# A graph network kernel: the edge rows are gathered and scanned outside the gates of the GRU steps

## The chip, the cores and the metric

One core of one Trainium2 chip runs the whole kernel as one program. The metric is the device time of one execution in microseconds (us), as the median of several runs; less is better. The engines are TensorE (PE in the profile), VectorE (DVE), ScalarE (ACT), GpSimd (POOL) and SyncE (SP). Each has its own queue of instructions, in order, and they meet in semaphores. DMAs are issued by SP, ACT and POOL.

## The reference

A graph of 6250 nodes with 64 features and 200000 edges goes through four layers, each added to its input. What matters here is the first and the last:

```python
def step(feat, _):                                    # layer 0, four steps
    transformed = einsum('nd,khd->knh', feat, W) + b[:, None, :]
    msgs = transformed[etypes, src]                   # 200000 edges
    a = segment_sum(msgs, dst, num_segments=num_nodes)
    return gru_cell(a, feat, w_ih, w_hh, b_ih, b_hh)  # the gates: two sigmoids, one tanh
...
seg_sum = segment_sum(edge_attr, row, num_segments=N) # layer 3: 32 attributes of each edge
seg_max = segment_max(edge_attr, row, num_segments=N) # summed and maximised by source node
```

Layer 1 is an attention over the same edges, layer 2 a plain sum of messages. Neither they nor the perceptron at the end are touched by the change.

## The kernel before

The edges are never walked one by one in the layers. A first stage sorts them and scatters their counts into matrices of bytes in DRAM (`mat_d`: 49 blocks of 128 source nodes times 4 edge types, each 128 x 6272; and 7 pieces `ext_d` for edges that collide). The sum over the edges is then a matrix product of messages with these pieces.

Layer 0 has four such steps. Step 0 reads every piece whole. Steps 1, 2 and 3 (`for st in range(1, STEPS)`) take the pieces in two halves of 3136 columns, so that a step has MPS = 406 turns, called ticks here: HALF_AT = 203 for each half. At each tick one half piece is widened from bytes to fp32r into one of five buffers `full` and contracted by seven matmuls (line 864). DVE widens the ticks with `m % 5 in (1, 3)` in two casts (lines 1475 and 1476), ACT the other three of five (line 1022), both four ticks ahead of the contraction (`LEAD`). At the end of every step come the gates (`gates`, `grown`): for seven groups of 448 columns PE multiplies (line 890), ACT takes sigmoids and tanh (lines 1104, 1112), and DVE combines them (lines 1611 to 1622) and increments `s_h` once a group, so that `s_h` is 7 after the gates of step 0, 14 after those of step 1 and 21 after those of step 2. The next step needs these features.

Beside steps 1 to 3 runs work for layer 3. The 200000 edge attributes, in sorted order, are cut in 32 slabs (NS) of 49 columns; a column is one row of 32 floats in each of 128 partitions.

- POOL gathers a slab by 49 indirect DMAs (line 672), one for each column. It has three slab buffers (SLABS = 3): before slab n it waits until slab n - 3 has been stored (`s_wr`). Six gathers are in flight at most (`s_at`, FETCHES = 6). Before slab 0 it waits for the sums and masks of the blocks up to the last but one. Ahead of the even slabs 2 to 16 it also fetches values for a fix-up of colliding edges (line 658), and ahead of the odd slabs 3 to 17 it scatters them back (lines 662 and 664) once DVE has done `fixed(j)`, which follows the scan of slab n - 2.
- DVE scans a slab by 64 scan instructions (lines 1563 and 1565), four at a tick on every second tick, LUMPS = 16 portions; the first portion waits for all 49 gathers to land (line 1558 is the first instruction behind that wait, output `keep`).
- ACT issues the store of the scanned slab (`stored`, line 1081).

`slab_turns` on line 213 writes this order out: at which tick the 16 portions of each slab come (`SCANS`) and after which tick it is stored (`STORES`). It works from a supposed 78 us per slab, 850 us per step and 1.97 us per tick. A tick number is counted from the start of step 1; those of a step run before its gates, so that a slab whose portions go beyond tick 405 is scanned partly before and partly after the gates. This gives these first ticks: step 1: slabs 0 to 10 at 6, 46, 85, 125, 164, 204, 244, 283, 323, 362, 402; step 2: slabs 11 to 20 at 30, 64, 98, 132, 169, 208, 248, 287, 327, 367; step 3: slabs 21 to 31 at 2, 36, 70, 104, 138, 173, 212, 252, 291, 331, 371. A slab's last portion is 30 ticks behind its first.

One more piece of work sits in POOL's queue: seven gathers `TRe<-two_d` in each of steps 1 to 3 (`gathered(st)`, line 613), for the messages of the colliding edges. `GATHERED` on line 231 says between which slab columns they are issued. DVE waits for them at EXTRA_TICK = 195 (`message_extra`, lines 1457 and 1459), then PE contracts those pieces at the end of each half.

After the gates of step 3 the layers 1 to 3 follow, behind a barrier of all engines. POOL's last work ahead of it is a memset and 16 small operations (lines 677 to 681).

Of the kernel before, what the change touches and what calls it, by code (L numbers as in the profile page):

```python
# [47 lines left out]
NG = HQ // GW  # L48
# [10 lines left out]
NS = EC // SLAB  # L59
# [80 lines left out]
MPS = len(PIECES) // (STEPS - 1)  # L140
# [65 lines left out]
LUMPS = 2 * FA // LUMP  # L206


SLABS = 3
SLAB_US, STEP_US, TICK_US, LATE_US = 78, 850, 1.97, 13  # L210


def slab_turns():

    scans, stores, free = {}, {}, 2
    for n in range(NS):
        st, rest = divmod(max(LATE_US + SLAB_US * n, 0), STEP_US)
        i = int(rest / TICK_US)  # L220
        first = max(MPS * st + i if i < MPS else MPS * (st + 1) + 2, free)
        for k in range(LUMPS):
            scans[first + 2 * k] = (n, k)
        free = first + 2 * LUMPS + 2
        stores[free - 1] = n
    return scans, stores


SCANS, STORES = slab_turns()
assert len(SCANS) == NS * LUMPS and max(STORES) < MPS * (STEPS - 1)  # L230
GATHERED = {(6, 0): 1, (16, 15): 2, (27, 0): 3}


def node_rows(tile, rows):
# [65 lines left out]
def build(nc, x, src, dst, attr, etype, W0, b0, wih, whh, bih, bhh, W1g, a1, u3, W13, b13, W23, b23, out):  # L300
# [31 lines left out]
    def sb(st, name, shape, dt=F32):  # L332
        return st.enter_context(nc.sbuf_tensor(f"{name}_{next(made)}", shape, dt))
# [37 lines left out]
    with top:  # L371
# [40 lines left out]
        with Phase() as ph:  # L412
# [69 lines left out]
            first = sb(ph, "first", [P, 1])  # L482
# [96 lines left out]
            def _(pool):  # L579
# [24 lines left out]
                def gathered(st):  # L604
                    if st == 0:
                        pool.wait_ge(s_ext, 32)
                        for k in range(3):
                            pool.wait_ge(s_td[k], 16 * ((NB + 2 - k) // 3))
                    else:
                        for p in (NB - 1, NB - 2):  # L610
                            pool.wait_ge(s_ts[p % 2], 16 * stores_of(st, p))
                    for g in range(NX):
                        pool.indirect_dma_start(te[:, g, :] if st == 0 else TRe[:, g, :], None, msg_d if st == 0 else two_d,
                                                bass.IndirectOffsetOnAxis(exT[:, g:g + 1], 0)).then_inc(s_te, 16)
# [23 lines left out]
                for k in range(2):  # L638
                    pool.wait_ge(s_cso[k], 16 * (NB - 1) * NQ // 2)
                for n in range(NS):  # L640
                    if n == 1:
                        pool.wait_ge(s_us, PPS - 5)
                        pool.wait_ge(s_base, NB)
                    if n == 2:
                        pool.wait_ge(s_csm, NB * NQ)
                        pool.wait_ge(s_mk, NB * NQ)
                        pool.wait_ge(s_bo, 16 * NB)
                        for k in range(2):
                            pool.wait_ge(s_cso[k], 16 * NB * NQ // 2)
                            pool.wait_ge(s_mko[k], 16 * NB * NQ // 2)  # L650
                    if n >= SLABS:
                        pool.wait_ge(s_wr[n % SLABS], 16 * (n // SLABS))
                    j, part = divmod(n - 2, 2)
                    if 0 <= j < NSG:
                        if part == 0:
                            if j:
                                pool.wait_ge(s_cw, 32 * j)
                            pool.indirect_dma_start(e1["now"][:, :], None, csum_d,
                                                    bass.IndirectOffsetOnAxis(i8["at"][:, j:j + 1], 0)).then_inc(s_cg, 16)
                        else:  # L660
                            pool.wait_ge(s_cv, j + 1)
                            pool.indirect_dma_start(csum_d, bass.IndirectOffsetOnAxis(i1["to"][:, :], 0),
                                                    e1["now"][:, :], None).then_inc(s_cw, 16)
                            pool.indirect_dma_start(edge_d, bass.IndirectOffsetOnAxis(i1["to"][:, :], 0),
                                                    one8[:, :], None).then_inc(s_cw, 16)
                    for c in range(SLAB):
                        at = n * SLAB + c
                        if (n, c) in GATHERED:
                            gathered(GATHERED[n, c])
                        if at >= FETCHES:  # L670
                            pool.wait_ge(s_at[at % FETCHES], 16 * (at // FETCHES))
                        pool.indirect_dma_start(slab[n % SLABS][:, c, 0:FA], None, attr,  # L672
                                                bass.IndirectOffsetOnAxis(eid[:, at:at + 1], 0)).then_inc(s_at[at % FETCHES], 16)
# [84 lines left out]
            def _(pe):  # L758
# [86 lines left out]
                def contract_halves(st):  # L845
                    for m in range(MPS * (st - 1), MPS * st):
                        _, h, kind, c, k, _, _ = PIECES[m]
                        first = kind == "block" and c == k == 0
                        if kind == "extra":
                            if h == k == 0:  # L850
                                pe.wait_ge(s_m3, st + 1)
                            parts = TRe[:, k, :]
                        else:
                            t = turn(st, NB * h + c)
                            if k == 0 and NB * h + c < DIRECT:
                                pe.wait_ge(s_T, NB * st + c + 1)
                            elif k == 0:
                                pe.wait_ge(s_tl[t % TBUFS], 16 * loads_of(t))
                            parts = TR[t % TBUFS][:, k, :]
                        half_widened(pe, m)  # L860
                        for j in range(NG):
                            if first and h:
                                pe.wait_ge(s_evd, summed(st, 0) + j + 1)
                            mm = pe.matmul(accs[:, j, 0:GW], parts.bitcast(F32R),  # L864
                                           full[:, m % WIDES, j * GW:(j + 1) * GW].bitcast(F32R), start=first, stop=True,
                                           skip_group_check=True)
                        mm.then_inc(s_hu, 1)
                        if h == 0 and kind == "block" and (c, k) in PRODUCTS:
                            p = PRODUCTS[c, k]
                            if p == 2:  # L870
                                pe.wait_ge(s_h, NG * st)
                            pe.wait_ge(s_tc, NB * (st + 1) + p)
                            product(p, psT)
# [795 lines left out]
        with ExitStack() as late:  # L1669
# [44 lines left out]
            with Phase() as ph:  # L1714
# [53 lines left out]
                rest = [sb(ph, f"rest{k}", [NB, P]) for k in range(3)]  # L1768
# [351 lines left out]
            with ExitStack() as ph:  # L2120
# [18 lines left out]
                rest = NB * D + HALF  # L2139
# [88 lines left out]
                def _(dve):  # L2228
                    link = Chain(dve, s_v)

                    def widen(u):
                        if u >= len(units) or by_act(u):
                            return
                        n = sum(k for _, k in BANKS[units[u][0]])
                        dve.wait_ge(s_ld[u % NC], 16 * (u // NC + 1))
                        if u >= NW:
                            dve.wait_ge(s_us, u - NW + 1)
                        dve.tensor_copy(W[u % NW][:, 0:n].bitcast(F32R), C[u % NC][:, 0:n].bitcast(U16)).then_inc(s_wd, 1)  # L2238
# [82 lines left out]
                def _(act):  # L2321
# [4 lines left out]
                    def widen(u):  # L2326
                        if u >= len(units) or not by_act(u):
                            return
                        h, kind, s = units[u]
                        act.wait_ge(s_ld[u % NC], 16 * (u // NC + 1))  # L2330
                        if u >= NW:
                            act.wait_ge(s_us, u - NW + 1)
                        n = sum(k for _, k in BANKS[h])
                        own = C[u % NC][:, :].bitcast(U16 if kind == "block" else U8)[:, 0:n]
                        act.activation(W[u % NW][:, 0:n].bitcast(F32R), own, ACT.Copy).then_inc(s_wa, 1)  # L2335
# [112 lines left out]
```

## Time and profile before

| | us |
|---|---|
| median of 3 runs (6947.40 to 6965.39) | 6957.25 |
| the profiled execution's own time | 6971.02 |
| its span, first to last instruction | 6969.0 |
| gates of step 0, first matmul to last DVE result | 2910.9 to 2960.5 |
| gates of step 1 | 3840.4 to 3890.1 |
| gates of step 2 | 4754.1 to 4802.4 |
| gates of step 3 | 5602.5 to 5647.5 |
| first and last gather of an edge row, start | 2891.6 and 5544.4 |

Times within the span are counted from its first instruction. The view of the costliest groups gives, for each line, engine and output<-input, the busy time, the mean of one instruction and what ended the idle time before it. The view of waits gives who waited for whom in total, how many times, and the longest. The timeline gives start, duration, engine, line and operation, with the idle time before it in brackets. PEclk is the granted clock of TensorE as a share of its full speed.

### The profile page before, as it was taken

How to read it: one execution, taken by the hardware profiler on the slowest of the kernel's cores; microseconds unless marked ns; L12 is line 12 of the kernel's file. 1: busy time of each engine (PE TensorE's matmuls, PEld its weight loads, DVE VectorE, ACT ScalarE, POOL GpSimd, SP SyncE). 2: the span in 40 equal slices, each digit the busy share in tenths (PEclk: the TensorE clock that was granted, in tenths of full speed). 3: DMA queues.
4: the chain of work that ended last, by engine and by line, in shares of the span. 5: the costliest groups of instructions: out<-in, count | busy, mean ns of one | idle time of the engine just before them, and what ended most of it. 6: DMA issues, size and time to landing. Idle time of an engine off the chain costs nothing. (4 is left out here: it accounts for less than half of the span.)

```text
span 6969.0 us, 66354 instructions
## 1 busy us (share of the span) xinstructions
PE 4384.5 (63%) x21729; PEld 2796.4 (40%) x21729; DVE 4829.0 (69%) x9853; ACT 4456.7 (64%) x2943; POOL 3850.3 (55%) x3327
## 2 busy tenths in 40 slices
PE   0210127666644445488586876778877869888856
PEld 0110114333322223267576566666766731111145
DVE  9899986777744445576455865567855678888854
ACT  0000007999956557488587666877878848888855
POOL 0017776666666666577777777788877700000071
PEclk9655557888877778799798988889988965555588
DMA  9940016888845546498697787876977835555486
GB/s 413 428 121 0 1 41 247 301 291 300 301 171 197 191 172 227 148 304 294 189 290 240 219 266 226 252 267 230 317 250 260 279 115 211 223 216 231 176 306 218
DMA packets 523232, 1589.95 MB, mean 228 GB/s; under 512 B 148178, under 2 KB 207929, under 8 KB 493190
## 3 DMA queue, kind: packets, MB, share of 16 engines
q1 hardware_dynamic: 329082, 1408.51, 56.2%
q10 hardware_dynamic: 88332, 146.04, 6.1%
q0 software_dynamic: 105472, 31.16, 3.2%
q8 instruction: 171, 2.80, 0.2%
q14 instruction: 175, 1.43, 0.1%
HBM read 1046.14 MB, written 539.23 MB: 227 GB/s over the span
## 5 line engine op out<-in xcount | busy, mean ns | idle before, releaser
L1022 ACT ACTIVATE full<-ring 128x3136 fp32r<-128x3136 uint8 x731 | 1997.4, 2811 | 518.3 <-PE ps_all L864 342.1
L627 POOL DMA_INDIRECT mat_d<-cT,idxT x1563 | 1629.7, 1043 | 1174.6 <-DVE idxT L1303 460.4
L864 PE MATMUL ps_all<-full,TR 128*128 128x448 f32 x8232 | 1834.8, 382 | 352.5 <-DVE full L1476 230.8
L864 PEld LDWEIGHTS ps_all<-full,TR 128*128 128x128 f32 x8232 | 1594.2, 196 | 590.4 <-issue 185.4
L672 POOL DMA_INDIRECT two<-in_edge_attr,eid x1029 | 1298.3, 1262 | 446.8 <-issue 305.1
L815 PE MATMUL ps_all<-ring,T 128*64 128x448 f16 x8232 | 983.0, 403 | 763.3 <-ACT ring L1037 763.3
L815 PEld LDWEIGHTS ps_all<-ring,T 128*64 128x64 bf16 x8232 | 532.2, 125 | 1210.8 <-issue 594.4
L1036 ACT ACTIVATE ring<-ring 128x3136 uint16<-128x3136 uint8 x197 | 553.5, 2810 | 459.7 <-DMA ring<-mat_d 330.8
L1518 DVE SCALAR_TENSOR_TENSOR two<-two 128x392 f32<-128x392 uint16 x768 | 389.1, 564 | 622.1 <-DMA csum_d<-two 615.1
L672 POOL DMA_INDIRECT ring<-in_edge_attr,eid x539 | 676.2, 1255 | 202.2 <-issue 161.5
L1475 DVE CAST full<-ring 128x1568 fp32r<-128x1568 uint8 x487 | 479.8, 985 | 384.4 <-PE ps_all L864 201.8
L2192 POOL DMA_INDIRECT two<-seg_d,endI x49 | 87.5, 1787 | 1094.9 <-issue 1094.9
L767 PE MATMUL ps_all<-ident,two 128*128 128x128 f32 x448 | 109.0, 424 | 789.3 <-DVE two L1180 789.3
L1037 ACT ACTIVATE ring<-ring 128x3136 uint16<-128x3136 uint8 x197 | 551.6, 2800 | 0.0
L1476 DVE CAST full<-ring 128x1568 fp32r<-128x1568 uint8 x487 | 473.1, 971 | 0.0
L1971 ACT ACTIVATE L<-ps_all,bias 128x384 f32<-128x384 f32 x588 | 362.0, 624 | 102.1 <-PE ps_all L1925 102.1
L767 PEld LDWEIGHTS ps_all<-ident,two 128*128 128x128 f32 x448 | 87.4, 223 | 810.3 <-DVE two L1180 455.7
L1965 ACT ACTIVATE ps_all<-ad,as 128x384 f32<-128x384 f32 x588 | 374.3, 637 | 42.1 <-DVE bias L2091 14.4
L1179 DVE TENSOR_TENSOR two<-two 128x512 f32<-128x512 f32 x556 | 388.4, 699 | 2.6
L1180 DVE TENSOR_TENSOR two<-two 128x512 f32<-128x512 f32 x556 | 381.7, 686 | 0.0
L1054 ACT ACTIVATE X<-two 128x1568 uint8<-128x1568 uint16 x196 | 294.6, 1503 | 103.1 <-ACT X L1054 38.0
L1680 PE MATMUL ps_all<-two,HD 128*64 128x512 f32 (+1 forms) x832 | 354.3, 941 | 6.7 <-ACT L L1971 6.7
(419 smaller groups left out, 5501.2 us busy)
## 6 DMA issues: line engine op xcount, KB each, us to landing
ring<-mat_d SPq DMA_DIRECT2D x784, 784.0 KB, 6.3
mat_d<-ring SPq DMA_DIRECT2D x98, 1568.0 KB, 39.7
csum_d<-two SPq DMA_DIRECT2D x192, 784.0 KB
two<-csum_d SPq DMA_DIRECT2D x32, 3136.0 KB, 10.2
base_d<-two SPq DMA_DIRECT2D x49, 1568.0 KB
TR<-two_d SPq DMA_DIRECT2D x282, 256.0 KB, 5.9
C<-csum_d SPq DMA_DIRECT2D x17, 3136.0 KB, 10.3
C<-base_d SPq DMA_DIRECT2D x49, 800.0 KB, 11.0
```

What stands on the lines that cost most here:

```text
L627: pool.indirect_dma_start(mat_d, bass.IndirectOffsetOnAxis(idxT[:, col:col + 1], 0), cT[:, col:col + 1], None).then_inc(s_sc[k % AFLOAT], 16)
L672: pool.indirect_dma_start(slab[n % SLABS][:, c, 0:FA], None, attr, bass.IndirectOffsetOnAxis(eid[:, at:at + 1], 0)).then_inc(s_at[at % FET ...
L815: mm = pe.matmul(accs[h * D:(h + 1) * D, j, 0:GW], lhsT, ring[:, n % 6, h * HQ + j * GW:h * HQ + (j + 1) * GW], start=first, stop=True, sk ...
L864: mm = pe.matmul(accs[:, j, 0:GW], parts.bitcast(F32R), full[:, m % WIDES, j * GW:(j + 1) * GW].bitcast(F32R), start=first, stop=True, ski ...
L1022: act.activation(to, own, ACT.Copy).then_inc(s_ha, 1)
L1036: act.activation(to[:, 0, :], two[:, 0, :], ACT.Copy)
L1037: act.activation(to[:, 1, :], two[:, 1, :], ACT.Copy).then_inc(s_cva, 1)
L1179: dve.tensor_tensor(b[:, :, 0, :], a[:, :, 0, :], a[:, :, 1, :], ALU.min)
L1180: ended(dve.tensor_tensor(b[:, :, 1, :], a[:, :, 0, :], a[:, :, 1, :], ALU.max), [h])
L1475: dve.tensor_copy(to[:, 0:QW], own[:, 0:QW])
L1476: dve.tensor_copy(to[:, QW:HQ], own[:, QW:HQ]).then_inc(s_hd, 1)
L1518: ad = dve.scalar_tensor_tensor(CS[o % 2][:, h * sumW:(h + 1) * sumW], all4[:, at], 0.0, all4[:, at], ALU.mult, ALU.add, accum_out=rs[:, 4 ...
```

## The change

The ticks are no longer computed from supposed times but written down: step 1 has ten slabs (0 to 9), the first at tick 36; step 2 has eleven (10 to 20) and step 3 eleven (21 to 31), the first at tick 4 of the step. From slab to slab it is SPACE = 36 ticks. So the first ticks are 36, 72, ... 360 in step 1, and 4, 40, 76, ... 364 in steps 2 and 3, and no slab's portions lie on both sides of gates. POOL gets three waits on `s_h`: before slab 0 until the gates of step 0 are done, before slab 12 until those of step 1 are, before slab 23 until those of step 2 are. The seven gathers for colliding edges move from slab 6 column 0 to slab 5 column 20, from slab 16 column 15 to column 8, and from slab 27 column 0 to column 8.

```diff
-SLAB_US, STEP_US, TICK_US, LATE_US = 78, 850, 1.97, 13
+OPENING = {1: (0, 10, 36), 2: (10, 11, 4), 3: (21, 11, 4)}
+SPACE = 2 * LUMPS + 4
 def slab_turns():
-    scans, stores, free = {}, {}, 2
-    for n in range(NS):
-        st, rest = divmod(max(LATE_US + SLAB_US * n, 0), STEP_US)
-        i = int(rest / TICK_US)
-        first = max(MPS * st + i if i < MPS else MPS * (st + 1) + 2, free)
-        for k in range(LUMPS):
-            scans[first + 2 * k] = (n, k)
-        free = first + 2 * LUMPS + 2
-        stores[free - 1] = n
+    scans, stores = {}, {}
+    for st, (lo, many, tick) in OPENING.items():
+        for n in range(lo, lo + many):
+            at = MPS * (st - 1) + tick + SPACE * (n - lo)
+            for k in range(LUMPS):
+                scans[at + 2 * k] = (n, k)
+            stores[at + 2 * LUMPS + 1] = n
+            assert at + 2 * LUMPS + 1 < MPS * st
     return scans, stores
-GATHERED = {(6, 0): 1, (16, 15): 2, (27, 0): 3}
+GATHERED = {(5, 20): 1, (16, 8): 2, (27, 8): 3}
+GATED = {0: 1, 12: 2, 23: 3}
...
                 for n in range(NS):
+                    if n in GATED:
+                        pool.wait_ge(s_h, NG * GATED[n])
```

## Rows read from the trace of the kernel before

**Rows 1.** The waits of all engines, steps 1 to 3 (2960.5 to 5602.5 us): total, times, longest.
```profile
engine line waited for: us in total, times, longest us
...
DVE keep L1558 <- DMA two<-in_edge_attr,eid: 239.3, 17, 25.3
PE ps_all L864 <- DVE full L1476: 230.8, 20, 18.9
...
DVE keep L1558 <- DMA ring<-in_edge_attr,eid: 138.9, 10, 20.5
...
DVE X L1459 <- DMA TRe<-two_d,exT: 61.9, 2, 48.5
```

**Rows 2.** The busy time by stretch: steps 1 to 3 and the gates of all steps.
```profile
core 0: us, PE busy (x) PEld busy (x) DVE busy (x) ACT busy (x) POOL busy (x), PEclk, DMA share, GB/s
...
2960.50:3840.40 879.90, 664.83 (x2933) 565.44 (x2933) 543.93 (x1323) 676.18 (x261) 652.75 (x516) 0.88 0.85 261
...
3890.10:4754.10 864.00, 666.48 (x2931) 569.73 (x2931) 542.04 (x1310) 670.33 (x257) 657.53 (x519) 0.88 0.82 263
4754.10:4802.40 48.30, 30.50 (x123) 11.62 (x123) 33.90 (x56) 12.57 (x23) 37.02 (x38) 0.79 0.12 26
4802.40:5602.50 800.10, 648.72 (x2931) 555.96 (x2931) 535.58 (x1279) 663.49 (x255) 615.85 (x483) 0.92 0.82 279
...
2910.90:2960.50 49.60, 30.08 (x123) 11.85 (x123) 38.12 (x63) 22.23 (x27) 38.32 (x38) 0.81 0.25 68
3840.40:3890.10 49.70, 31.22 (x123) 11.63 (x123) 33.87 (x56) 14.82 (x22) 28.16 (x29) 0.81 0.35 31
...
5602.50:5647.50 45.00, 23.62 (x112) 8.13 (x112) 32.48 (x52) 12.32 (x22) 0.00 (x0) 0.82 0.00 1
```

**Rows 3.** The waits of GpSimd, 2840 to 5602 us.
```profile
POOL two L672 <- issue: 305.1, 998, 1.2
POOL ring L672 <- issue: 161.5, 530, 0.3
POOL two L672 <- DMA two<-in_edge_attr,eid: 96.7, 30, 18.3
POOL two L672 <- DMA csum_d<-two: 44.9, 1, 44.9
POOL ring L672 <- DMA ring<-in_edge_attr,eid: 36.2, 8, 15.1
POOL csum_d L662 <- DVEq L1593: 7.5, 1, 7.5
```

**Rows 4.** GpSimd's timeline: slab 0 begins, slab 1 begins, last gather of slab 31.
```profile
start us, us, engine line op out<-in xcount [idle before <-releaser]
...
2891.64 3.53 POOL L672 DMA_INDIRECT two<-in_edge_attr,eid  x1 [44.88 <-DMA csum_d<-two]
...
2960.40 0.94 POOL L672 DMA_INDIRECT ring<-in_edge_attr,eid  x1 [0.30 <-issue]
...
5544.36 0.94 POOL L672 DMA_INDIRECT ring<-in_edge_attr,eid  x1 [0.30 <-issue]
```

**Rows 5.** GpSimd's busy time in slabs 0, 1 and 29 (line 672 alone).
```profile
2891.60:2960.40 68.80, 53.82 (x49) 0.85 0.36 109
2960.40:3041.90 81.50, 66.85 (x49) 0.89 0.86 295
...
5318.20:5393.50 75.30, 60.36 (x50) 0.89 0.74 256
```

**Rows 6.** GpSimd's groups, first in the gates of step 2, then in ticks of step 3.
```profile
L672 POOL DMA_INDIRECT ring<-in_edge_attr,eid x32 | 31.8, 995 | 9.8 <-issue 9.8
...
L672 POOL DMA_INDIRECT two<-in_edge_attr,eid x98 | 122.7, 1252 | 29.9 <-issue 29.3 <-DMA two<-in_edge_attr,eid 0.6
```

**Rows 7.** DVE's group of line 1620, in the gates of step 1, then of step 3.
```profile
L1620 DVE TENSOR_TENSOR idxT<-idxT,X 128x448 f32<-128x448 f32 x7 | 4.4, 625 | 0.2
...
L1620 DVE TENSOR_TENSOR idxT<-idxT,X 128x448 f32<-128x448 f32 x7 | 4.4, 624 | 0.2
```

**Rows 8.** Timelines: slab 31's scan begins (tick 371), then the gates of step 3.
```profile
5546.82 0.32 DVE L1558 TENSOR_TENSOR keep<-srcK 128x49 f32<-128x49 f32 x1 [14.12 <-DMA ring<-in_edge_attr,eid]
...
5602.54 1.72 PE L890 MATMUL ps_all<-two,Wg 128*64 128x448 f32 x8 [2.98 <-DVE two L1486]
```

**Rows 9.** DVE's timeline: the scans of slab 9 (step 1) and slab 23 (step 3, tick 70) begin.
```profile
3757.01 0.21 DVE L1558 TENSOR_TENSOR keep<-srcK 128x49 f32<-128x49 f32 x1 [16.34 <-DMA two<-in_edge_attr,eid]
...
4926.72 0.21 DVE L1558 TENSOR_TENSOR keep<-srcK 128x49 f32<-128x49 f32 x1 [1.72 <-DMA two<-in_edge_attr,eid]
```

**Rows 10.** GpSimd's timeline: the scatter ahead of slab 13, behind slab 12.
```profile
4008.25 1.11 POOL L662 DMA_INDIRECT csum_d<-e_now,j_to  x1 [0.30 <-issue]
```

**Rows 11.** DVE's timeline: slab 10's first portion, at tick 402 of step 1.
```profile
3833.78 0.21 DVE L1558 TENSOR_TENSOR keep<-srcK 128x49 f32<-128x49 f32 x1 [15.48 <-DMA ring<-in_edge_attr,eid]
...
3838.06 3.87 DVE L1486 TENSOR_TENSOR two<-two,ps_all 64x448 f32<-64x448 f32 x7
```

## The prediction, written before the changed kernel ran

> **What bounds the kernel now.** I read the views in this order: waits, busy time by stretch, GpSimd's waits and timeline, then single stretches.
>
> The waits of steps 1 to 3 show it at once: DVE waits 27 times at the start of a slab's scan for gathers to land, 239.3 + 138.9 = 378 us in all, and PE waits 231 us for DVE's casts, which stand behind those waits in DVE's queue [rows 1]. No compute engine is full meanwhile. Step 1 takes 879.9 us with 676 us of ACT, 665 us of PE and 544 us of DVE [rows 2].
>
> GpSimd looks idle too, at 653 us of 880, but its waits say otherwise. Its idle time behind line 672 is 0.3 us of issue before each of 1528 gathers (305.1 + 161.5 us), and 133 us of waiting for earlier gathers to land; for DVE it waited once, 7.5 us [rows 3]. It never waited for a free slab buffer. From 2891.64 to 5545.30 it issues without a pause it could have avoided [rows 4]: 2653.7 us for 32 slabs, 82.9 us each. A slab in quiet ticks takes 75.3 us [rows 5]. So from the start of slab 0 to the scan of slab 31 the path is GpSimd's queue, and the ticks follow it. Behind it come 5602.54 - 5546.82 = 55.7 us of remaining ticks up to the last gates [rows 8], and then everything else, moved as a whole.
>
> I use that model: time = start of the gathers + GpSimd's stream + the ticks after slab 31 + a constant.
>
> **The change part by part.**
>
> *The wait before slab 0.* Slab 0 began at 2891.6, when the last wanted sums had landed; now it waits for the end of the gates of step 0, 2960.5 [rows 2, 4]. Nothing hides this: the whole stream stands behind that instruction. +69 us. If these gates ended sooner without gathers beside them, they could at best take the 45.0 us of step 3's instead of 49.6 [rows 2], -4.6; I take 0, since step 3's also lack the next step's first messages. Low end 64, high end 69.
>
> *Slab 0 beside ticks instead of gates.* It took 68.8 us; slab 1, wholly beside ticks, took 81.5 [rows 5]: up to +12.7. But a gather is longer beside ticks (1252 ns against 995 in gates [rows 6]) because it meets DVE's work there, and the number of casts in the whole stream does not change, so if each costs GpSimd the same wherever it falls, the sum is 0. I take +5, keep 0 and 12.7.
>
> *Waits before slabs 12 and 23.* Slab 9's gathers ended and its scan began at 3757 (tick 362) [rows 9]. In the new order it is tick 360; the remaining 46 ticks at 55.7 / 35 = 1.59 us make 73 us, and 49.7 us of gates bring the end of gates 1 to 123 us behind it. GpSimd meanwhile gathers slabs 10 and 11, some 165 us (two slabs of 82.9). It comes to slab 12 when the semaphore has long passed. Likewise slab 23: after slab 20 it has two slabs to gather, and the ticks and gates take 42 x 1.59 + 48.3 = 115 us. Cost 0 for both, and slabs 11 and 22 are still gathered beside gates; only the gates of step 0 become free of them.
>
> *What is late in step 2.* The scatter ahead of slab 13 waits for the fix-up behind slab 11's scan, whose last portion moves from tick 60 to tick 70. A step's tick 70 came 4926.7 - 4802.4 = 124 us after the gates [rows 9, 2], so 123 + 124 + about 5 for the fix-up = 252 us behind slab 9's keep. GpSimd reached this scatter at 4008.25, 251 us behind [rows 10]. It would be idle some 1 to 10 us. I take +6, with 0 and 25 as ends (25: the ten ticks that the scan moved, at about 2.2 us with waits, in full). Against it, the 7.5 us that slab 7's scatter waited for slab 5's fix-up [rows 3] go, since slab 5 is now scanned as soon as it lands: -7.5.
>
> *The scans' new ticks.* 28 of the 32 first ticks move later: by 30 at slab 0, falling to 1 at slab 8, slab 10 across the gates, and by 1 to 16 in steps 2 and 3. Slabs 9, 20, 30 and 31 move earlier, by 2, 3, 3 and 7. While the gathers are the bound this costs nothing, the scan waits for the landing anyway. Buffers stay free in time: slab n - 3 is scanned when slab n - 2 lands. Only the last one counts: slab 31 goes from tick 371 to 364, so 7 more ticks stand behind it: +11 us.
>
> *Slab 10 off tick 402.* DVE waited 15.5 us there and its evacuation stood behind it [rows 11]. The wait goes, but GpSimd, late by then, is what is late next, so 0; ends -4 (shorter gates at a better clock) and 0.
>
> *The moved extra gathers.* The longest single wait in the ticks was 48.5 us for them in step 1 [rows 1]. Column 20 of slab 5 is 29 gathers of 1.6 us, 46 us, earlier in GpSimd's stream, which is itself 69 us later. Behind slab 4's landing come 3 us of scatter, 20 gathers (32 us), about 16 us of landing waits (133 us over the eight slabs that follow a scatter [rows 3]), the seven themselves (9 us) and their landing (5 us): 65 us. Tick 195 stands 15 ticks, 24 us, behind that landing, so DVE waits some 40 us. Then 21 ticks and the change of halves bring slab 5's turn at about 107 us, and it lands at about 105: absorbed. In steps 2 and 3 the wait is 10 to 15 us, covered by the 85 us of the next slab. 0; ends 0 and +20.
>
> *Gates without gathers.* In gates 1, with gathers beside them, DVE's line 1620 takes 625 ns; in gates 3, with none, 624 [rows 7]. No gain. The Trainium skill ("SBUF — State Buffer", section "SBUF: two separate sides") says that a port pair is shared between VectorE and GpSimd and held exclusively for a whole instruction, by a DVE instruction in a 2-port mode or, against a GpSimd operation that reads SBUF, one with two SBUF inputs. By it, line 1620 has two SBUF inputs and could be held up beside gathers; these two rows show no such thing, and if all three gates fell to 45.0 us the sum would be 13 us less. The other half of the same section, that a DMA issued by GpSimd starves while DVE holds the pair, agrees with the 1252 against 995 ns.
>
> Sum: 69 + 5 + 6 - 7.5 + 11 = 83.5 us. On the profiled execution, 6971.0 becomes 7054.5 (span 7052.5). That execution stood 13.8 us above the median of the runs, 6957.25; on the median's footing the forecast is 7040.8.
>
> **The rivals.**
>
> *A, faster: the gathers run quicker than they did.* The new order has the same time as the old one if the 32 slabs take (5602.5 - 2960.5 - 67 - 1.5) / 32 = 80.4 us each; they took 82.9. That is only 3% off. The place is line 672 and the 133 us of landing waits, the extra seven gathers and the clusters of casts met after each stall. At 79 us a slab the time would be 6957 - 45 = 6912. For it: the slabs at quiet ticks take 75. Against: fix-ups, casts and landings are the same in number, and the row for slab 1 shows 81.5. 11%; a further 6% that it lands within 0.3% of before (21 us, about what a measurement can tell from no change).
>
> *B, slower still: the schedule slips at tick 195 and at slab 13.* If half of the 40 us wait for the extra rows isn't absorbed and slab 13's scatter waits its 25 us, and slab 0 costs its 12.7, the sum is 83.5 + 20 + 19 + 7.7 = 130, time 7087. For it: 48.5 us were lost there before. Against: the next slab is later anyway. 12%.
>
> *C, the waits bind.* The change says that nothing is gathered beside the gates; by my working that is untrue of slabs 11 and 22. If GpSimd were early it would stand still for up to one gates' length at slabs 12 and 23, and lose 20 to 40 us: 7070. For that two slabs would have to take under 123 us, against 165. 4%.
>
> **How the numbers follow.** The forecast has 67%. Its own range is 7020 to 7075 (the terms at their low ends, or at their high ends without the slips of rival B). For 8 in 10, I reach down to part of A, where a slab takes 81.3 us and the time is 32 x 0.9 = 28 us over before's, 6985, and up to B, 7087. Slower by over 0.3% has the forecast, B and C: 0.83. Faster 0.11, same 0.06.
>
> **What would show it.** The first gather of slab 0 at about 2961, in the timeline; the last at about 5617; gathers present in gates 1 and 2 and absent in gates 0; slab 31's keep about 67 us ahead of the last gates; steps 1 and 2 as long as before or longer. A wait of GpSimd for `s_h` appears once, before slab 0. Wrong would be a GpSimd stream under 2590 us, or scans that find their slab landed and ticks that run at ACT's or PE's own pace.

## The result and the profile after

The changed kernel takes 7011.8 us (median of 9 runs, 6995.1 to 7027.0) against 6956.9 us (median of 10) for the kernel before: a ratio of 1.0080, 95% interval 1.0067 to 1.0093. It is slower, by 55 us where 83.5 were forecast.

The profiled execution of the changed kernel took 7034.5 us, 22.6 above its median; the one of before stood 14.1 above its own. So the 63.7 us between the two spans hold some 9 us that are no part of the change. Of these, 5.6 lie ahead of it: the gates of step 0 ended at 2966.1 instead of 2960.5 (in the traces of the other kernels below, which do the same work ahead of slab 0, they ended anywhere from 2944 to 2972). The stretch that the change can touch, from the end of the gates of step 0 to the first matmul of the gates of step 3, took 2642.0 us before and 2696.9 after: 54.9 more, which is the difference of the medians. From here on I compare this stretch.

The busy time by stretch of the changed kernel, to be compared with [rows 2]: first steps 1, 2 and 3, then the gates of steps 0, 1, 2 and 3. The columns are busy us of each engine (with instructions), granted clock of TensorE, DMA share and GB/s.

```profile
core 0: us, PE busy (x) PEld busy (x) DVE busy (x) ACT busy (x) POOL busy (x), PEclk, DMA share, GB/s
2966.10:3877.80 911.70, 669.66 (x2933) 569.48 (x2933) 543.95 (x1312) 676.51 (x261) 687.59 (x557) 0.86 0.82 253
3927.00:4803.70 876.70, 660.31 (x2933) 564.73 (x2933) 542.12 (x1320) 670.27 (x257) 673.71 (x524) 0.88 0.82 260
4852.20:5663.00 810.80, 649.10 (x2931) 556.34 (x2931) 534.96 (x1279) 663.83 (x255) 615.72 (x484) 0.91 0.81 275
2916.60:2966.10 49.50, 30.08 (x123) 11.83 (x123) 37.91 (x63) 22.21 (x27) 0.00 (x0) 0.81 0.16 55
3877.80:3927.00 49.20, 32.26 (x123) 11.87 (x123) 33.83 (x56) 14.98 (x23) 28.85 (x31) 0.78 0.19 22
4803.70:4852.20 48.50, 30.73 (x123) 11.60 (x123) 33.84 (x56) 12.40 (x23) 37.22 (x38) 0.78 0.12 25
5663.00:5709.70 46.70, 25.32 (x112) 8.54 (x112) 32.47 (x52) 12.30 (x22) 0.00 (x0) 0.81 0.00 1
```

All three steps are longer, by 32, 13 and 11 us, and PE, DVE and ACT have the same work in them as before. Only the gates of step 0 are free of gathers (POOL x0), and they took 49.5 us instead of 49.6. Beside the gates of steps 1 and 2 GpSimd issued 31 and 38 instructions, where it had issued 29 and 38: there the change doesn't do what it says.

GpSimd's waits from 2840 us to the gates of step 3, against [rows 3]. The diff adds lines, so numbers behind it are three higher: what was line 672 is line 675, and 662 is 665.

```profile
engine line waited for: us in total, times, longest us
POOL two L675 <- issue: 302.7, 993, 0.3
POOL ring L675 <- issue: 161.7, 528, 1.1
POOL two L675 <- DVEq L1627: 113.3, 1, 113.3
POOL two L675 <- DMA two<-in_edge_attr,eid: 88.2, 35, 11.6
POOL ring L675 <- DMA ring<-in_edge_attr,eid: 33.4, 11, 16.9
...
POOL csum_d L665 <- DVEq L1596: 2.2, 1, 2.2
```

The new wait shows once, before slab 0: 113.3 us for DVE's increment of `s_h` at line 1627. Slabs 12 and 23 have no such row. DVE's and PE's waits from 2966.1 to 5663 us, against [rows 1]:

```profile
PE ps_all L867 <- DVE full L1479: 344.6, 26, 22.6
DVE keep L1561 <- DMA two<-in_edge_attr,eid: 311.4, 19, 29.5
...
DVE keep L1561 <- DMA ring<-in_edge_attr,eid: 175.4, 10, 27.3
...
DVE X L1462 <- DMA TRe<-two_d,exT: 54.6, 3, 24.8
```

DVE's waits for gathers to land rose from 378 to 487 us and PE's waits for the casts behind them from 231 to 345: the scans stand ready and the slabs come late. Last, the timelines of the ends of the stream (first gather of slab 0; the memset that follows slab 31's last gather; slab 31's scan; the gates of step 3), against [rows 4] and [rows 8]:

```profile
2967.02 0.98 POOL L675 DMA_INDIRECT two<-in_edge_attr,eid  x1 [113.33 <-DVEq L1627]
...
5594.90 0.18 POOL L680 MEMSET two<- 128x64 f32 x1
...
5596.27 0.21 DVE L1561 TENSOR_TENSOR keep<-srcK 128x49 f32<-128x49 f32 x1 [27.26 <-DMA ring<-in_edge_attr,eid]
...
5663.01 0.60 PE L893 MATMUL ps_all<-two,Wg 128*64 128x448 f32 x2 [2.98 <-DVE two L1489]
```

Slab 0's first gather came at 2967.0, the last gather at 5594.0 (5617 was forecast), and slab 31's scan 66.7 us ahead of the gates (67 was forecast).

This gives a ledger by the model of the prediction. I made the same one of most kernels below (us; "start" is the first gather, counted from the end of the gates of step 0; "stream" from there to the end of the last gather; "tail" from there to the gates of step 3):

```
                                        start   stream   tail   together
before                                  -68.9   2653.7   57.2   2642.0
after                                    +0.9   2627.9   68.1   2696.9
no waits on the gates, new ticks        -68.8   2665.6   69.0   2665.8
old ticks, wait before slab 0            +0.9   2631.9   56.5   2689.4
new ticks, wait before slab 0 alone      +0.9   2630.7   66.9   2698.6
waits before slabs 0, 11 and 22          +0.9   2708.9   68.5   2778.3
changed, step 3's scans seven later      +0.9   2630.2   56.8   2687.9
ten gathers in flight                   -70.6   2610.6   56.3   2596.3
before, extra rows early                -69.7   2645.1   57.2   2632.6
before, step 3's scans late             -70.2   2649.1   30.4   2609.3
eleven in flight and scans late         -69.3   2587.5   30.3   2548.5
no waits, slab 0 at tick 6              -68.7   2688.0   67.8   2687.1
```

Each line is one execution, so it has scatter. Held against the medians, each counted from the kernel before beside it, the last column agrees within 9 us, except for eleven in flight: 93.5 us gained here, 75.3 by the medians.

### The profile page after: what moved, and what is told of

The parts are those of the page before. It is cut to its first block and busy times, and to the rows that moved or that the text cites. A ratio compares the mean times of both kernels' runs of the same rounds, so it can differ in the third digit from the quotient of the medians.

```text
span 7032.7 us, 66356 instructions
## 1 busy us (share of the span) xinstructions
PE 4394.0 (62%) x21729; PEld 2802.2 (40%) x21729; DVE 4827.1 (69%) x9853; ACT 4458.0 (63%) x2943; POOL 3866.3 (55%) x3327
## 5 line engine op out<-in xcount | busy, mean ns | idle before, releaser
L628 POOL DMA_INDIRECT mat_d<-cT,idxT x1563 | 1647.1, 1054 | 1163.3 <-DVE idxT L1306 460.5
```

What stands on the lines that cost most here:

```text
L628: pool.indirect_dma_start(mat_d, bass.IndirectOffsetOnAxis(idxT[:, col:col + 1], 0), cT[:, col:col + 1], None).then_inc(s_sc[k % AFLOAT], 16)
```

## The experiments

Each was timed beside the kernel before on the same chip; times are medians, the ratio is to the kernel before with its 95% interval.

**Is it the waits or the ticks?** The first kernel is the changed one without the three waits.

```diff
-GATED = {0: 1, 12: 2, 23: 3}
+GATED = {}
```

> The changed kernel without any of its three waits on the gates; new ticks and moved extra gathers kept. Theory (GpSimd's stream of gathers is the bound; the wait before slab 0 delays it by 75 us in the profile, and slab 31 at tick 364 instead of 371 adds 7 ticks of 1.59 us behind it): the stream starts at about 2892 again, the last gather ends at 5545 less some 15 to 25 us, time 6957 + 11 - 20 = 6950, within 6935 to 6968. Rival 1 (the new ticks themselves cost the time, since slabs are spaced or placed worse): near 7012. Rival 2 (half and half): about 6980.

It took 6987.8 us, ratio 1.0035 (1.0022 to 1.0047): neither the 6950 of the theory nor the 7012 of the first rival. GpSimd's timeline shows why:

```profile
3156.12 1.36 POOL L665 DMA_INDIRECT csum_d<-e_now,j_to  x1 [44.87 <-DVEq L1596]
```

This is the scatter ahead of slab 3. It waits for the fix-up behind slab 1's scan, and slab 1 now comes at tick 72. GpSimd was early again and stood 44.9 us. The start came back (-68.8) and the stream grew by 12 us instead of shrinking: the late first ticks stop GpSimd on their own account. The other 12 us of its loss are the tail, 69.0 instead of 57.2. In the changed kernel the price in the stream is hidden under the wait before slab 0, since a stream that starts 70 us later isn't early for slab 1.

The second is the kernel before with the wait alone.

```diff
                 for n in range(NS):
+                    if n == 0:
+                        pool.wait_ge(s_h, NG)
```

> The kernel before with one line added: GpSimd waits before slab 0 for the end of the gates of step 0. Ticks and extra gathers as before. Theory: the delay of the stream's start, about 70 us, passes to the end but for what the stream gets back in fewer stalls (0 to 25 us): 6957 + 70 - 12 = 7015, within 7000 to 7030, with the last gather some 55 us later than before. Rival 1 (the ticks cost it): 6957 to 6970. Rival 2 (the old ticks, made for an early start, absorb nothing and fare worse than the new ones): over 7030.

7017.9 us, ratio 1.0079 (1.0064 to 1.0094), where the changed kernel has 1.0080. GpSimd's waits show it once:

```profile
POOL two L674 <- DVEq L1626: 115.8, 1, 115.8
```

By the times, the wait before slab 0 is enough for the whole loss: +69.8 at the start, and the stream gives 21.8 back. The ledger has 47 us for it and not 56; the execution that was profiled was the fastest of the five, 11 us below their median. By slab, the stream's gain came early: 4.8 in slab 0, 4.7 in slabs 1 and 2, 11.5 in slab 3; from slab 4 on the two streams differ by under 3 us a slab.

The third keeps this wait and drops the other two from the changed kernel.

```diff
-GATED = {0: 1, 12: 2, 23: 3}
+GATED = {0: 1}
```

> The changed kernel with the wait before slab 0 alone; those before slabs 12 and 23 are gone. Theory: GpSimd reaches both slabs after the gates have ended, in the changed kernel's trace by 44 us (slab 12: 3971 against 3927) and 34 us (slab 23: 4886 against 4852), so nothing changes: 7012, within 7002 to 7022. Rival (these waits hold something up): 20 us or more less.

7023.5 us, ratio 1.0082 (1.0066 to 1.0099): no change beyond the intervals, as expected. Its median stands 1.5 us outside the range given, but it was timed beside a kernel before at 6962.2 and the ratios hardly differ. Those two waits are passed without stopping.

**What if the gates are really left free?** The waits move one slab forward.

```diff
-GATED = {0: 1, 12: 2, 23: 3}
+GATED = {0: 1, 11: 2, 22: 3}
```

> The changed kernel with the second and third wait one slab earlier, before slabs 11 and 22, so that no edge row is gathered beside the gates of steps 1 and 2 but the last columns before them. Theory: slab 11 starts at the end of the gates, about 44 us later than in the changed kernel (3883 to 3927), slab 22 about 40 us later (4812 to 4852); each idle stretch adds to the stream, less what later stalls give back: 7012 + 84 - 15 = 7080, within 7060 to 7100. The gates themselves stay at 48 to 50 us. Rival (gates are slowed by the gathers beside them, through the shared ports): the gates of steps 1 and 2 fall by 3 to 5 us each. That would be seen in the trace, though not in the sum.

7094.5 us, ratio 1.0186 (1.0170 to 1.0202), by the ratios 74 us more than the changed kernel (81 in the ledger). GpSimd's waits have two rows for it, 89 us together:

```profile
POOL csum_d L665 <- DVEq L1627: 47.4, 1, 47.4
POOL ring L675 <- DVEq L1627: 41.6, 1, 41.6
```

And its gates of steps 1 and 2, now with 3 and 6 GpSimd instructions beside them instead of 31 and 38:

```profile
3867.80:3917.50 49.70, 31.30 (x123) 11.70 (x123) 33.81 (x56) 15.03 (x23) 2.00 (x3) 0.81 0.04 14
4832.60:4880.90 48.30, 30.67 (x123) 11.69 (x123) 33.81 (x56) 12.40 (x23) 5.50 (x6) 0.79 0.05 15
```

49.7 and 48.3 us, the very times of [rows 2]. The gates of steps 1 and 2 gain nothing from GpSimd's silence; the silence costs its whole length (89.0 us) less what the stream wins back (8 us).

**The tail.** The changed kernel with step 3's scans seven ticks later, so that slab 31 is at tick 371 again.

```diff
-OPENING = {1: (0, 10, 36), 2: (10, 11, 4), 3: (21, 11, 4)}
+OPENING = {1: (0, 10, 36), 2: (10, 11, 4), 3: (21, 11, 11)}
```

> The changed kernel with step 3's slabs seven ticks later (the first at tick 11, so slab 31 at 371, where the kernel before had it). Theory: GpSimd's stream stays as it is, and seven ticks of 1.59 us fewer stand behind slab 31: 7012 - 11 = 7001, within 6994 to 7008; slab 31's first scan to the last gates 57 us instead of 67. Rival (the tail does not depend on the tick, or later scans delay the gathers of step 3 by a full buffer): 7012 or more.

7006.8 us, ratio 1.0064 (1.0052 to 1.0076). Against the changed kernel's 1.0080 that is 11 us by the ratios, but only 3 by the medians (51.7 and 54.9 us above the kernel before beside each), and the two intervals overlap: the time alone does not settle it. The tail does: 56.8 us from last gather to gates in its trace (5584.8 to 5641.6) instead of 68.1.

**Is GpSimd's stream the bound at all?** Both kernels with only every second column of a slab gathered (25 of 49). The sums and maxima over edge attributes are then wrong; all else is done in full.

```diff
                     for c in range(SLAB):
+                        if c % 2:
+                            continue
...
```

(The numbers of landed gathers that GpSimd and DVE wait for are changed to match.)

> The kernel before with every second column of a slab not gathered (25 of 49; the output of layer 3 is then not the reference's). All scans, ticks, waits and stores stay. Theory: GpSimd's stream is the bound, at half its length it is not; DVE's waits for landings all but vanish and steps 1 to 3 fall to the pace of ticks, 406 x 1.6 to 1.7 us and 30 us for the change of halves and the extra rows, so some 690 to 730 us each instead of 880, 864 and 800: 6957 - 430 = 6530, within 6450 to 6620. Rival (the steps are bound by DMA traffic or by DVE's scans, gathers being incidental): less than 150 us gained.

> The changed kernel with the same gathers left out. Theory: with GpSimd off the path neither the late start nor the new ticks cost anything, so the time is that of the kernel before with half the gathers within 15 us (slab 0 lands at 38 us behind the gates, before tick 36). Rival (the new ticks have a price of their own, in DVE's order): still 40 to 60 us slower than its counterpart.

6664.6 us, ratio 0.9580 (0.9566 to 0.9594), and 6659.5 us, ratio 0.9576 (0.9562 to 0.9590). With the stream off the path the change costs nothing: the 55 us have become -5, inside the uncertainty. The theory of the bound holds. The rival of DMA traffic doesn't: in step 2 the bytes moved fell by 2% only (227.4 to 223.3 MB) and the step by 13%, with the DMA engines busier than before (0.93 instead of 0.82). The size of the gain was missed: 292 us and not 430. Steps 1 to 3 of the kernel before with half the gathers:

```profile
2952.40:3753.50 801.10, 653.76 (x2933) 554.84 (x2933) 543.61 (x1322) 675.74 (x261) 336.68 (x261) 0.92 0.93 282
3802.00:4556.30 754.30, 648.05 (x2931) 552.01 (x2931) 539.85 (x1310) 668.74 (x257) 352.66 (x275) 0.95 0.93 296
4605.90:5291.60 685.70, 636.92 (x2931) 544.14 (x2931) 532.83 (x1279) 661.95 (x255) 302.38 (x224) 0.99 0.92 319
```

Step 3 runs at 685.7 / 406 = 1.69 us a tick, as supposed; steps 1 and 2 need 801 and 754 us even so. In the waits of this trace DVE stands 223 us for the pieces themselves (`ring<-mat_d`, 56 times; 162 us before), 130 of them in step 1, 61 in step 2 and 33 in step 3. The DMA engines are busy for 0.93, 0.93 and 0.92 of the steps, that is 745, 701 and 631 us, hardly less than the 748, 708 and 656 us that follow from [rows 2]. This points at the DMA engines as the next bound behind the gathers; no run isolates it.

**The landing waits.** The kernel before with ten gathers in flight; the four more semaphores are those of the earlier scatters, counted on from their last values.

```diff
-FETCHES = 6
+FETCHES = 10
...
-            s_at = dma_sems(*(t + f"fetched{k}" for k in range(FETCHES)))
+            s_at = dma_sems(*(t + f"fetched{k}" for k in range(FETCHES - AFLOAT))) + s_sc
```

> The kernel before with ten gathers in flight instead of six (four semaphores of the earlier scatters used again). Theory: the 126 us in which GpSimd waits for landings behind the scatters are on the path, and ten in flight cover 16 us of latency instead of 10, so most of them go: last gather 80 to 110 us earlier, 6957 - 90 = 6867, within 6840 to 6910. Rival 1 (landings are no loss, since descriptors queue elsewhere and each gather then takes longer): within 10 us of 6957. Rival 2: the 15 us waits turn into waits of DVE for the same late landings at the slab's end; they are early in the slab, so this should not be seen.

6906.2 us, ratio 0.9928 (0.9915 to 0.9941): 50 us faster, half of what I expected. GpSimd's waits for landings:

```profile
POOL two L673 <- DMA two<-in_edge_attr,eid: 41.2, 11, 11.8
...
POOL ring L673 <- DMA ring<-in_edge_attr,eid: 25.8, 3, 16.0
POOL csum_d L663 <- DVEq L1594: 17.9, 3, 7.6
```

They fell from 137 to 67 us, and the waits for fix-ups rose from 7.5 to 17.9. Of the 70 us won there the stream kept 43: 10 went to the fix-ups, 11 to issue and 6 to the gathers' own time. The scatter of one byte per row (line 664 before) needed 19.9 to 26.3 us to land, and the gathers issued behind it landed only after it: in the kernel before, the seventh gather behind each of the eight scatters, which waits for the first one's landing, starts 0.4 to 1.4 us after the scatter has landed. The four more gathers in flight took 70 / 8 / 4 = 2.2 us each off the landing waits behind a scatter.

**DVE's longest wait.** At tick 195 of step 1 DVE stood 48.5 us for the extra rows; PE (50.8 us) and ACT (50.1 us) stood behind it. The kernel before with step 1's seven extra gathers inside slab 5.

```diff
-GATHERED = {(6, 0): 1, (16, 15): 2, (27, 0): 3}
+GATHERED = {(5, 10): 1, (16, 15): 2, (27, 0): 3}
```

> The kernel before with the seven extra gathers of step 1 between columns 9 and 10 of slab 5 instead of ahead of slab 6, about 66 us earlier in GpSimd's order. Theory: DVE's longest wait (48.5 us before its operation on the extra rows at tick 195, step 1) falls to about nothing, but GpSimd's stream keeps its length and slab 5 waits in its place, so the time stays at 6957, within 10 us. Rival (the longest wait in the list is on the path): 20 to 45 us faster.

6953.9 us, ratio 0.9993 (0.9984 to 1.0002): no change that the interval shows (11 us faster to 1 slower), where the rival asked for 20 to 45. GpSimd's waits for fix-ups fell from 7.5 to 1.5 us, which may be worth the 6 us between the medians. The wait of 48.5 us is gone, and slab 5's scan, which had no wait before, has one in its place. DVE's waits show the rest of it, in one of the other steps:

```profile
DVE X L1459 <- DMA TRe<-two_d,exT: 13.7, 1, 13.7
```

And the timeline the start of slab 5's scan:

```profile
3406.68 0.22 DVE L1558 TENSOR_TENSOR keep<-srcK 128x49 f32<-128x49 f32 x1 [14.86 <-DMA two<-in_edge_attr,eid]
```

**Fewer ticks behind the last slab.** The kernel before with other ticks for slabs 21 to 31: slab 31 at tick 389, a portion on each of 16 ticks in a row.

```diff
+        if st == 2 or n >= 21:
+            first, gap = MPS * 2 + 9 + 38 * (n - 21), 1 if n == NS - 1 else 2
+        else:
+            gap = 2
         for k in range(LUMPS):
-            scans[first + 2 * k] = (n, k)
-        free = first + 2 * LUMPS + 2
+            scans[first + gap * k] = (n, k)
+        free = first + gap * LUMPS + (2 if gap == 2 else 1)
```

> The kernel before with step 3's scans later alone, as in the run with eleven in flight. Theory: GpSimd's last gather ends when it did, 17 instead of 35 ticks stand behind it, DVE has 2.0 us of work in each of the last 16: 6957 - 22 = 6935, within 6928 to 6945. Rival 1 (step 3 reaches tick 389 later than the gathers, so that the ticks bind): 6945 to 6957. Rival 2 (later ticks cost as in the changed kernel): over 6957.

6933.5 us, ratio 0.9963 (0.9951 to 0.9975). Slab 31's scan and the gates of step 3:

```profile
5530.90 0.26 DVE L1562 TENSOR_TENSOR keep<-srcK 128x49 f32<-128x49 f32 x1 [21.67 <-DMA ring<-in_edge_attr,eid]
...
5559.73 1.01 PE L894 MATMUL ps_all<-two,Wg 128*64 128x448 f32 x2 [4.57 <-DVE two L1490]
```

28.8 us lie between them, where [rows 8] has 55.7.

Both together, with eleven gathers in flight (the semaphore of the scatter of colliding edges is the eleventh), and the ticks of the diff above:

```diff
-FETCHES = 6
+FETCHES = 11
...
-            s_at = dma_sems(*(t + f"fetched{k}" for k in range(FETCHES)))
+            s_at = dma_sems(*(t + f"fetched{k}" for k in range(6))) + s_sc + [s_xs]
```

> The kernel before with eleven gathers in flight (five semaphores of earlier work used again) and step 3's scans later: first ticks 9, 47, ... 351 and slab 31 at tick 389, its 16 portions on 16 ticks in a row. Theory: the two gains lie on the same path one behind the other and add up. Ten in flight gave 49 us; the eleventh covers 1.6 us more of each of some eight waits that were left at 7 to 9 us, so 10 more; the ticks behind slab 31 fall from 35 to 17, 18 x 1.59 = 29 us, less 7 us for the denser scans on DVE: 6957 - 49 - 10 - 22 = 6876, within 6860 to 6895. Rival (the later ticks of step 3 delay buffers and stop GpSimd): 6900 or more.

6884.9 us, ratio 0.9893 (0.9878 to 0.9908). The gains add up within the uncertainty (the ratios of the two parts make 0.9891, without the eleventh gather), as for two parts of one path that lie one behind the other. This kernel is 75 us faster than the one before and 130 faster than the changed one.

**A miss.** To show that the late ticks of slabs 0 and 1 alone cost the kernel without waits its 25 us, I put the ten slabs of step 1 back by 30 ticks, slab 0 to tick 6.

```diff
-OPENING = {1: (0, 10, 36), 2: (10, 11, 4), 3: (21, 11, 4)}
+OPENING = {1: (0, 10, 6), 2: (10, 11, 4), 3: (21, 11, 4)}
-GATED = {0: 1, 12: 2, 23: 3}
+GATED = {}
```

> The changed kernel without its three waits on the gates, and with step 1's slabs 30 ticks earlier (first ticks 6, 42, ... 330; steps 2 and 3 as changed). Theory: without the waits the new ticks cost 25 us, since slab 0 came at tick 36 and slab 1 at 72, so that GpSimd, early again, stood 45 us before slab 3's scatter, which waits for slab 1's fix-up. With slab 1 at tick 42 (46 in the kernel before) this stand goes; what is left is the 11 us of seven more ticks behind slab 31 and a few us at slab 13: 6957 + 8 = 6965, within 6955 to 6975, and no wait over 5 us before line 665 at slab 3. Rival (spacing or steps 2 and 3 cost the 25 us): 6980 or more.

7006.6 us, ratio 1.0066 (1.0052 to 1.0079): 41 us above the expectation, and where the rival would have it. The wait before slab 3 went as expected, and the stream was 26 us ahead of before's at the end of slab 9. But slab 9 now came at tick 330. GpSimd gathered slabs 10, 11 and 12 while DVE went through the other 76 ticks and the gates, and then:

```profile
POOL csum_d L665 <- DVEq L1596: 76.3, 1, 76.3
```

It stood 76.3 us at the scatter ahead of slab 13, for slab 11's fix-up at ticks 40 to 70 of step 2. The mechanism is that of slab 3 in the first experiment, at another place. I had checked the handshake for the slab I moved and not for the gap that moving ten slabs opened behind them. So the ticks do have a price of their own when the stream starts early: they must never let GpSimd come to a scatter before DVE has scanned the slab two before.

## Why the prediction came out as it did

The direction, the place and the mechanism were right; the sum was 28.6 us too high. Term by term, on the stretch between the gates of steps 0 and 3:

- *The wait before slab 0*, +69: measured +69.8.
- *Slab 0 beside ticks*, +5 between 0 and 12.7: slab 0 took 71.7 us instead of 68.8. All 1568 gathers took 1974.5 us of GpSimd's own time before and 1979.9 after, +5.4 in all, but in the other traces with all gathers this sum runs from 1961 to 1985, so the 5.4 can't be told from 0. This bears out the argument for 0, that DVE's casts cost GpSimd the same wherever they fall: before, 694 gathers overlapped a cast of bytes (lines 1475 and 1476) and took 1611 ns in the mean, the others 980; after, they were 697 at 1623 and the others at 975.
- *Waits before slabs 12 and 23*, 0: no row of either, and the run without them is the same.
- *Fix-up waits*, +6 at slab 13 and -7.5 at slab 7: measured 2.2 us in all against 7.5, so -5.3 instead of -1.5.
- *Landing waits*: I gave them no term. They went from 137.4 us (96.7, 36.2 and 4.5 in three rows) to 121.6: -15.8. This is the step that failed most. I took the 133 us in [rows 3] as a constant of the eight scatters. Over all traces with all gathers and six in flight they are 130 to 137 us in the four kernels with the ticks of before in steps 1 and 2 (before has the highest) and 108 to 123 in the six with the new ones. So some 13 us belong to the new ticks or to the extra gathers moved with them, and the rest is scatter. Moving step 1's extra gathers alone left 131. By what the waits get shorter, no run shows.
- *GpSimd's other DMAs* (fix-ups, extra rows), no term: 54.2 us before, 46.6 after, -7.5, of which 6.0 are step 3's seven extra gathers, 13.3 us ahead of slab 27 and 7.3 inside it. I had given their move a term of 0.
- *Issue*: 466.6 to 464.4, -2.2.
- *Seven more ticks behind slab 31*, +11: the tail grew from 57.2 to 68.1, +10.9; moved back, it was 56.8.
- *Gates without gathers*, 0: confirmed in the gates of step 0 of the changed kernel and in those of steps 1 and 2 with the waits one slab earlier. DVE's line 1620 (1623 after) took 625 ns in the gates of step 0 without gathers beside it and 625 in those of step 1 with them. The rule of the Trainium skill that was weighed here ("SBUF — State Buffer", section "SBUF: two separate sides"), by which an instruction with two SBUF inputs may be held up by a GpSimd operation that reads SBUF, did not bite on these gathers.

Nearly all that was missed lies on one side: apart from the start, no term came out above its forecast by more than 0.4. Together 69.8 + 5.4 - 5.3 - 15.8 - 7.5 - 2.2 + 10.9 = 55.3, and 54.9 measured.

Of the extra rows of step 1 I had written a wait of 40 us at tick 195; it was 24.8, and absorbed: slab 5's scan still waited 3.1 us for its gathers, and the run with early extra rows shows the same for a wait of twice the size.

Of the rivals, none came. A (faster gathers) had its point at 80.4 us a slab; the measured 2627.9 / 32 = 82.1 went a third of the way from 82.9. B (slips) wasn't seen. C was disproved as worked out, and the run with the waits one slab earlier shows what it would have cost: 74 us, more than the 30 I gave it.

One thing the forecast had no idea of: the ticks and the wait before slab 0 do not add up. The new ticks without waits cost 24 us of the stretch (2665.8 against 2642.0), the wait alone 47, both 55; by the medians 26, 56 and 55. The forecast took the later ticks as free while the gathers are the bound. That holds only for a stream that starts late: without the wait GpSimd stood 44.9 us for slab 1's fix-up.

## What to carry to other kernels

Where one queue is never free of work between two points, its length is the time: the sum of its own items, its start and what stands behind its last item gave the forecast, and waits on all other engines were only shadows of it (DVE's longest, 48.5 us, could be removed for no more than 11 us and perhaps nothing; seven ticks behind the last item were worth 11 us, eighteen 27). Keeping such a queue quiet beside a critical stretch pays only if that stretch gets faster; look for its instructions with and without the neighbour before adding the wait. And a written schedule that spaces work evenly must be checked against every handshake at its seams, since a queue that runs ahead meets the next one.

## What the runs showed of the hardware

- A gather that GpSimd issues took 940 ns at the least and 944 to 954 in the median beside the gates' fp32 instructions on DVE, and 1252 in the mean in ticks with DVE's casts and scans [rows 6]; those that overlapped a cast of bytes took 1611 in the mean (694 of them), all others 980. DVE's own instructions took the same time with and without gathers: 625 and 624 ns for line 1620, and 543.6 us of DVE in step 1 with half the gathers against 543.9 with all.
- DMAs that GpSimd issues landed in order as far as these traces show (45 landings of the kernel before, no later one ahead of an earlier). Behind a scatter of 4 bytes a row (8.0 to 13.5 us to landing) and one of 1 byte a row (19.9 to 26.3 us) GpSimd stood for its gathers' landings 137 us in all with six in flight, 67 with ten and 57 with eleven.
